# First attention of a four-layer kernel: another order of products, query groups, weight folding and quantizing passes over its rounds

**Profiler page.** One profiled execution on the slowest core, in us unless ns is written; L12 is line 12 of the kernel. 1 busy time (PEld: TensorE's weight loads), 2 busy tenths in 40 slices (PEclk: granted clock), 3 DMA queues, 4 the chain that ended last, 5 costly groups with the idle time before them and its releaser, 6 DMA issues.

```text
span 214.8 us, 4433 instructions; the slowest of 8 cores (211.7 to 214.8 us)
## 1 busy us (share of the span) xinstructions
PE 190.6 (89%) x1285; PEld 141.1 (66%) x1285; DVE 127.6 (59%) x372; ACT 118.1 (55%) x265; POOL 55.0 (26%) x42
## 2 busy tenths in 40 slices
PE   0878999999999899999959899878899878999995
PEld 0534588887778688787637467545565556588883
DVE  1355999985302358777486575533776448957620
ACT  2138976733446577755541585467866629355230
POOL 1015899920010000000001001109000544937200
PEclk9999999999999999999975899999999999999999
DMA  4999999999999999999954055000500050163300
GB/s 84 290 325 325 347 359 318 315 339 312 359 340 328 339 345 332 333 266 241 249 172 168 0 166 232 2 0 0 198 0 2 6 162 34 24 272 98 98 2 24
DMA packets 8471, 41.91 MB, mean 195 GB/s; under 512 B 960, under 2 KB 1792, under 8 KB 6272
## 3 DMA queue, kind: packets, MB, share of 16 engines
q1 hardware_dynamic: 8448, 41.63, 60.4%
HBM read 41.50 MB, written 0.13 MB: 194 GB/s over the span
## 4 chain that ended last, share of the span: by engine, by line
PE 71%; DVE 12%; issue 8%; ACT 4%; POOL 1%; DMA 1%; DVEq 1%; ACTq 0%; POOLq 0%
PE banks L572 11%; PE banks L552 11%; PE banks L635 4%; PE banks L682 4%; PE banks L621 4%; PE banks L652 4%; PE banks L674 4%; PE banks L609 3%; PE banks L563 3%; PE banks L459 3%; PE banks L664 3%; PE banks L640 2%; PE banks L470 2%; PE banks L530 2%; PE banks L455 1%
## 5 line engine op out<-in xcount | busy, mean ns | idle before, releaser
L552 PE MATMUL banks<-WGr,XTr 128*128 128x512 f32 (+1 forms) x144 | 36.6, 404 | 0.1
L1387 POOL TENSOR_TENSOR WGr<-ringGU,WGr 128x1024 fp32r<-128x1024 f32 x12 | 30.9, 2577 | 1.0 <-ACT WGr L1174 1.0
L552 PEld LDWEIGHTS banks<-WGr,XTr 128*128 128x128 f32 x144 | 26.9, 188 | 5.9 <-issue 0.7
L1174 ACT CAST WGr<-ringGU 128x1024 fp32r<-128x1024 f32 x24 | 24.5, 1044 | 6.0 <-PE banks L552 5.0
L572 PE MATMUL banks<-ringD,WORK 128*128 128x256 f32 (+1 forms) x112 | 26.6, 381 | 0.0
L572 PEld LDWEIGHTS banks<-ringD,WORK 128*128 128x128 f32 (+1 forms) x112 | 20.2, 190 | 2.8 <-issue 0.7
L1396 POOL TENSOR_TENSOR WGr<-ringGU,WGr 128x512 fp32r<-128x512 f32 x12 | 16.4, 1364 | 12.1 <-ACT WGr L1174 7.3
L1405 POOL TENSOR_TENSOR rstd<-vare,minus_half 128x1 f32<-128x1 f32 x9 | 4.9, 548 | 56.1 <-ACT twork L1143 30.4
L1296 ACT ACTIVATE WORK<-banks,WORK,rstd 128x256 f32<-128x256 f32 x32 | 17.8, 560 | 2.4 <-DVE WORK L999 1.4
L935 DVE SCALAR_TENSOR_TENSOR WORK<-banks,score,WORK 128x176 f32<-128x176 f32 (+12 forms) x46 | 14.3, 368 | 5.3 <-PE banks L552 3.4
L986 DVE TENSOR_TENSOR WORK<-banks,cosq 96x512 f32<-96x512 f32 x8 | 5.5, 687 | 17.1 <-PE banks L621 16.9
(11 more groups left out here) (233 smaller groups left out, 352.8 us busy)
## 6 DMA issues: line engine op xcount, KB each, us to landing
ringGU<-in_w SPq DMA_DIRECT2D x14, 1024.0 KB, 8.2
ringD<-in_w SPq DMA_DIRECT2D x14, 512.0 KB, 11.4
rawB<-in_B SPq DMA_DIRECT2D x4, 960.0 KB, 21.1
rawB<-in_B SPq DMA_DIRECT2D x4, 896.0 KB, 12.8
rawA<-in_A SPq DMA_DIRECT2D x4, 896.0 KB, 18.5
ringGU<-in_w1ffn SPq DMA_DIRECT2D x3, 1024.0 KB, 23.4
rawA<-in_Wq SPq DMA_DIRECT2D x4, 512.0 KB, 16.0
rawA<-in_Kq SPq DMA_DIRECT2D x4, 384.0 KB, 18.4
```

The costliest lines, as they stand in the source:

```text
L552: last = mm(bank[:, 0:width(g)], XTr[:, x, k, :], WGr[:, m % 2, y, w, k * GW:k * GW + width(g)], start=(k == 0 and x + y == 0), stop=(k == ...
L1174: sc.copy(WGr[:, m % 2, 0, w, :], ringGU[:, ring_slot(f, g), w * KD * GW:(w + 1) * KD * GW]).then_inc(sem(("gate_high", "up_high")[w]), 1)
L1387: g_.tensor_tensor(WGr[:, m % 2, 1, 1, :], ringGU[:, ring_slot(f, g), o:2 * o], WGr[:, m % 2, 0, 1, :].bitcast(F32), ALU.subtract)\
```

**Starting point.**

| | us |
|---|---|
| time, median of 2 runs | 216.67 (216.43 to 216.91) |
| the profiled execution's own time | 216.31 |
| its span (slowest core, core 1) | 214.8 |
| spans of the 8 cores | 211.7 to 214.8 |
| granted TensorE clock, mean over the span, by core | 0.976 to 1.000 |

**Computes.**

```python
# L1 attention: 16 heads, K=128, latent context 64 wide, query latent 192 wide
q_hk = (hidden_q @ Wq.T).reshape(B, S, H, K)
q_big = einsum('bshk,hkq->bshq', q_hk, w_kc_q)
q_big = rope(q_big); kv_r = rope(kv_c)
q_r = einsum('bshq,hqr->bhsr', q_big, W_qr)
k_r = einsum('bld,hdr->bhlr', kv_r, W_kr)
attn = softmax(einsum('bhsr,bhlr->bhsl', q_r, k_r))
ctx_c = einsum('bhsl,bld->bhsd', attn, kv_r)
out = (einsum('bhsd,hkd->bhsk', ctx_c, w_kc_kv) reshaped) @ Wo.T
# L1 feed-forward, right behind it: each of three 256x1024 weight matrices becomes
scale = mean(abs(w)) + 1e-5
wq = clip(round(w / scale), -1, 1)
```

**Modification.** Within the first attention (`l == 0`):

- `weighted(t - 4)` is issued ahead of `narrow(t - 1)` for rounds up to 9; for pairs 6 and 7 (rounds 10 and 11) it comes behind `transposes`.
- `output(t - 5)` is issued behind `transposes` instead of ahead of `queries`.
- `queries(1)` to `queries(3)` go from rounds 0, 2, 4 to rounds 1, 3, 5, on TensorE and ScalarE.
- Of the four folding steps that stood ahead of the rounds one stays; two go to round 0 and one to round 2.
- The magnitude sums follow in rounds 2, 4, 6 instead of 3, 5, 7. The passes over the first matrix go from rounds 4, 5, 7 to 3, 4, 5; those over the second from 8, 9 and behind the rounds to 7, 8, 9; in rounds 8 and 9 a pass stands ahead of `norm` instead of behind it. The third matrix keeps two passes behind the rounds.

In the last feed-forward layer one matrix product that nobody reads (`keep_clock(2)`: 128x256) is issued between the transposes and the router's logits.

```diff
-SUMS_AT = (2, 4, 6)
-QUANT_AT = ((4, 5, 7), (8, 9))
+WARM_FFN_LOGITS = 2
+SUMS_AT = (1, 3, 5)
+QUANT_AT = ((3, 4, 5), (7, 8, 9))
...
+        FILL_AT = {0: FUSE_FILL[2:4], 2: FUSE_FILL[4:]}
...
                 if f == 0:
                     pe.wait_ge(sem("mixing_loaded"), 16)
+                else:
+                    keep_clock(WARM_FFN_LOGITS, PB[3])
...
                 if l == 0:
                     queries(0)
-                    fuse(0, FUSE_FILL[1:])
+                    fuse(0, FUSE_FILL[1:2])
                 for t in range(PAIRS + 5 + l):
                     if l == 0 and t == PAIRS + 1:
                         fuse(1, FUSE_DRAIN[:1])
                     if 0 <= t - 2 < PAIRS:
                         scores(t - 2)
+                    if l == 0 and 0 <= t - 4 < PAIRS and t < PAIRS + 2:
+                        weighted(t - 4)
                     if 0 <= t - 1 < PAIRS:
                         narrow(t - 1)
-                    if l == 0 and 0 <= t - 4 < PAIRS:
-                        weighted(t - 4)
                     if l == 0 and t - 1 in SUMS_AT:
                         weight_sum(SUMS_AT.index(t - 1))
                     if l == 0 and t < PAIRS:
                         wide(t)
-                    if l == 0 and 0 <= t - 5 < PAIRS:
-                        output(t - 5)
+                    if l == 0 and t in FILL_AT:
+                        fuse(0, FILL_AT[t])
...
-                    if l == 0 and t % 2 == 0 and t // 2 + 1 < NHG:
-                        queries(t // 2 + 1)
+                    if l == 0 and t % 2 and (t + 1) // 2 < NHG:
+                        queries((t + 1) // 2)
                     if 0 <= t - 3 - l < PAIRS:
                         transposes(t - 3 - l)
+                    if l == 0 and PAIRS + 2 <= t < PAIRS + 4:
+                        weighted(t - 4)
+                    if l == 0 and 0 <= t - 5 < PAIRS:
+                        output(t - 5)
...
                     if l == 0 and t < PAIRS:
                         passes(t)
                         rope(t)
+                    elif l == 0:
+                        passes(t)
                     if 0 <= t - 2 - l < PAIRS:
                         norm(t - 2 - l)
-                    if l == 0 and t >= PAIRS:
-                        passes(t)
...
                 if l == 0:
-                    weights_quantized(WQ_ORDER[1], 2)
                     for step in range(2):
                         weights_quantized(WQ_ORDER[2], step)
```

More of the change, by code:

```diff
@@ L1332, in attention @@
                         contexts(t - 4)
+                    if l == 0 and t in FILL_AT:
+                        fuse(0, FILL_AT[t])
                     if l == 0 and t < 6:
                         magnitudes(t // 2, t % 2)
-                    if l == 0 and t % 2 == 0 and t // 2 + 1 < NHG:
-                        queries_copied(t // 2 + 1)
+                    if l == 0 and t % 2 and (t + 1) // 2 < NHG:
+                        queries_copied((t + 1) // 2)
                     if 0 <= t - 3 - l < PAIRS and not (l == 1 and t > PAIRS):
```

**After the run.** The edit saved 2.1% of the run time.

The changed kernel takes 212.3 us (median of 11 executions) against 216.93 us for the kernel before on the same chips: a ratio of 0.979, 95% interval 0.9751 to 0.983. That is 4.6 us less, 2.1% (by the interval 1.7% to 2.5%).

A forecast was written before the change was run, and what follows sets the result against it. TensorE was taken to bound the first attention, the last rounds to move its end. Gains of 1.1, about 1.5 and about 1 us made 3.6 us: 213.0 us with the clock's fall, 211.2 without; predicted 212.2, range 210.0 to 214.9 us.

The forecast's parts named there:

- The sum: Whole program: 3.6 us gained at full clock; slowest span 211.2 us with the fall kept, 209.5 us without it.
- The fall of the clock costs core 1 up to 3.1 us: End of first attention, about half clock from 109 to 121 us: up to 3.1 us against core 2; shorter gaps may remove it.
- a time with the fall kept and one without: Whole kernel: 213.0 us if core 1's clock still falls, 211.2 us if not; 212.2 us expected.
- The quantizing pass ahead of the last maxima: Last rounds, VectorE: the 1.28 us pass moves ahead of the normalization, where VectorE idled for ScalarE; 1.1 us gained.
- The last transposes ahead of weighted and output products: End of first attention, TensorE: last transposes go first, taking one copy out of the serial end; about 1.5 us gained.
- Weighted and output products between wide and narrow cover the rope waits: First attention's rounds, TensorE: these products cover most of the rope waits, about 1 us of 1.4 us.
- the way to a slower end: Weighted product waits for ScalarE's last copy, half a microsecond a round; clock drops earlier: 217.5 us; slower by over 2%: chance 0.03.
- The added product may help the last layer a little: Last feed-forward layer: core 7, 1.4 us over core 2, loses clock there; the unread product may help a little.

**Why the time came out where it was forecast, and which terms were off.**

The forecast was 212.2 us, and 212.3 us were measured; faster, as forecast. The sum came out right by luck: two errors in it cancelled.

**Main cause.** The end of the first attention had two gaps on TensorE, 1.8 and 1.0 us, in which it waited for ScalarE's copies, and on some cores the clock fell from full (2.4 GHz) to half (1.2 GHz) about 1 us behind the first. The change shortens this end, which is worth 1.74 us at full clock on every core, and its gaps, now 0.85 us and 0.5 to 0.6 us, no longer bring the clock down. With the gaps of the old kernel merely filled with unread products, the time fell by 2.4 us, from 217.34 to 214.92 us, though the attention was no shorter on its full-clock cores. These two, and 0.45 us of clock that four cores had lost in the last feed-forward layer, make the 4.6 us measured.

**The fall of the clock costs core 1 up to 3.1 us; shorter gaps may take it away.** Right in mechanism, but taken as a chance. The forecast stood midway between a time with the fall kept and one without. It went away in full in the profile of the changed kernel: the two fallen cores had lost 1.3 us in the attention and 2.0 us in the layer behind it. With a quantizing pass put back ahead of the last maxima the gap was 2.2 us and four cores of eight fell again. The Trainium skill ("TensorE: Matmul & The Clock Gate", section "What's actually happening") describes the reduced clock as the default state, released by activity, and says of the watching that "it doesn't reset when your kernel starts". By that rule one program can fall on some cores and not on others, and the runs agree: all eight cores of the old kernel had the same two gaps in its profile and two fell; over seven executions 22 of 56 core spans carry the fall (mean clock 0.976), and which cores they are changes from one execution to the next.

**The quantizing pass ahead of the last maxima: 1.1 us.** Right: with the pass put back behind the normalization the attention grew by 1.3 us on the cores at full clock. This is the largest single part of the shorter end, and the cheapest: VectorE was idle for ScalarE's exponentials while the pass waited its turn.

**The last transposes ahead of weighted and output products: about 1.5 us. This is the step that failed.** With TensorE's old order of products, and the pass where the change put it, the attention and the next layer together were only 0.3 us longer. With the pass put back and the new order kept, the end of the attention took 10.0 us at full clock, 0.4 us less than in the old kernel. Either way the order is worth 0.2 to 0.4 us there, not 1.5 us. The transposes did go 1.03 us earlier, but I followed TensorE's order alone. The copy that the next weighted product needs is made by ScalarE, whose program still has the copy of the previous weighted product ahead of it; it began only 0.24 us earlier. The serial end moved from TensorE's order to ScalarE's; that another order there would give the rest is argued from the timeline, no run tried it. The Trainium skill ("PSUM — Partial Sum Buffer", section "Engine vs sequencer instructions") says that the queues of ScalarE and VectorE are strict first-in, first-out. The trace agrees: the transposes were done at about 108.3 us, and ScalarE, idle for 1.22 us, started nothing until 109.08 us, when the weighted product was there, and copied that first; the copy of the transposes came behind it, at 109.25 us.

**Weighted and output products between wide and narrow cover the rope waits: about 1 us.** The waits for rope did go (1.4 us), but the rounds became 0.15 us shorter, not 1 us, because new waits of 1.5 us took their place. The weighted product, now earlier in its round, waited for the copy that ScalarE makes last in the previous round, behind the magnitudes, 1.1 us over three rounds; the scores waited 0.4 us. Nor was the cover what I took it for: the longer wait for rope, 0.91 us, lay in round 2, two rounds ahead of the first weighted product, and in its place now stands the group of query products (1.95 us) that the change moved to round 1. I had named the wait for ScalarE's copy as the way to a slower end, at half a microsecond a round in every round. It came in rounds 4 to 6, each behind a round with a magnitude, and not in the rounds after them. With the weighted product put back behind the narrow one the attention was 53.97 us, 0.4 us shorter than in the changed kernel: this part of the change costs a little.

**The added product may help the last layer a little.** The prediction read core 7's 1.4 us over core 2 as clock lost in this layer; 0.5 us of it was, and 0.7 us came in the layer ahead of the attention. The fall, 0.45 us on four cores, is gone, but with the product left out at most 2 of 32 core spans carry it. With the old order of the rounds and no such product it came on 17 of 32. So the new rounds have a part in it, though they end over 60 us ahead of the place. How is open: with the new end of the attention in both, TensorE's waits in the 10 us before the layer are the same with the old rounds and with the new.

**The sum.** 3.6 us forecast at full clock, 1.9 us measured (1.74 and 0.15); 0 to 1.7 us forecast for falls of the clock, weighed to the middle, about 2.85 us measured (2.4 and 0.45). The measured terms add up to 4.75 us beside the 4.6 us of the times; they come from different executions. The first error ran towards a faster kernel, the second towards a slower one.

**What to carry to other kernels.**

In the drain of a software pipeline, follow the last item through every engine's program order, not through one: a step started earlier gains nothing while the next engine has another item's work in front of it. Work with no hurry belongs where its engine would be idle for another one, behind the instruction that feeds that other engine and ahead of the one that waits for it. On eight cores the time is that of the unluckiest one, so gaps that cost clock on 40% of the core spans cost it in every execution of the old kernel; filling them with unread products, in one run, tells what the clock costs before anything is rebuilt.

**What the runs showed of the hardware.**

- TensorE's clock fell behind a gap of 1.8 us on two cores of eight, ahead of the next gap of 1.0 us, and behind a gap of 2.2 us on four of eight; the other cores had like gaps and kept it. In the profiles it did not fall in the attention behind gaps of about 0.9 and 0.5 us, nor of 0.72 and 0.98 us (old order of products). On core 1 it then stayed at 0.50 from about 110.0 to past 120 us, though TensorE was busy 9.02 us of these 10 us. Why it came back within 4 us behind the gap of 2.2 us is open.
- Products of 128x256 that nobody reads, three in the first gap and one in the second, kept the clock at 1.00 on all eight cores of the profile from 109 to 121 us.
- A fall of the clock late in the program depended on the order of rounds that end over 60 us earlier: 17 of 32 core spans against at most 2 of 32. No run here explains it.
